# A language-model tower of five stages: set-up, token tower, transitions between stages put in another order

## The edit

- The folding of the attentions' weights is no longer a block of its own. Its pieces run inside the tower's set-up block: transposes in one PSUM bank (`pb[5]`) in place of eight, the part that needs no transpose (`plain`) while VectorE waits for `erstd`, the part that reads the bank (`turned`) before it waits for `exTp`. ScalarE issues the tower's loads in the same block.
- The buffers `gel` are cleared by POOL in the set-up, not by VectorE at the start of the rounds.
- Rounds and logits belong to the same block as the set-up. The first messages and the products of the logits wait on `hm` by count.
- First attention: three loads go before POOL's other clears; the later stages' rows are turned and their columns made ahead of the pipeline; the pads of `va` come inside it.
- First mixture: the gate is in three pieces, and its softmax stands ahead of the first tile.
- Steps of the second attention that stand between steps of the first mixture are put half a block to a block earlier; the last stage's first steps stand between the second attention's last ones.

```diff
 def chunk_tower(nc, a, h_out, K, later, T, attention):
+        gel = [sb(f"gel{b}", [P, WIN + 1, NCH // 4]) for b in range(4)]
+        aw = attention(ctx, pb[5])
         with nc.Block() as block:
...
+                aw.sync(sp)
                 later.loads(sp)
...
+                aw.gpsimd(pool)
...
                 nc.gpsimd.tensor_tensor(est[:, 2, :], est[:, 1, :], K.mhalf[:, 0:1].broadcast_to([P, KJ]), ALU.pow) \
                     .then_inc(sem("erstd"), 1)
+                for g in gel:
+                    nc.gpsimd.memset(g[:, :, :], 0.0).then_inc(sem("gel0"), 1)
...
+                aw.vector(dve)
...
                 dve.sem_inc(sem("evar"), 1)
+                aw.plain(dve)
                 dve.wait_ge(sem("erstd"), 1)
...
                 dve.sem_inc(sem("exn"), 1)
+                aw.turned(dve)
                 dve.wait_ge(sem("exTp"), 1)
...
             def _(act):
+                T.loads(act)
...
             def _(pe):
+                aw.identity_made(pe)
                 pe.wait_ge(sem("loaded"), T.n_loads)
                 nc.tensor.transpose(pb[0][:, 0:NR], vrow[:, :], ident[0:NR, 0:NR]).then_inc(sem("vcolp"), 1)
+                aw.tensor(pe)
                 pe.wait_ge(sem("exn"), 1)
...
+                aw.bank_read(pe)
                 for c in range(2):
                     pe.wait_ge(sem("g1"), c + 1)
...
-        tower_rounds(nc, sem, pb, K, ...)
-        tower_logits(nc, sem, pb, K, ...)
+            tower_rounds(nc, block, sem, pb, K, ...)
+            tower_logits(nc, block, sem, pb, K, ...)

 # tower_rounds
-    with nc.Block() as block:
...
-                pe.wait_ge(sem("hm"), n + 1)
+            pe.wait_ge(sem("hm"), n + 1 if n >= NB else min(NB, 2 * n + 2))
...
-            for g in gel:
-                nc.vector.memset(g[:, :, :], 0.0).then_inc(sem("gel0"), 1)
             dve.wait_ge(sem("gel0"), NB)

 # tower_logits
-    with nc.Block() as block:
...
         for b in range(NB):
+            pe.wait_ge(sem("hm"), 4 * NB - NB + b + 1)
             nc.tensor.matmul(pb[b][:, :], bcw[:, :], hm[:, b * W:(b + 1) * W],

 # drain: a step can also be named
-    for k, last in steps:
+    for k, last, stage in steps:
+        if (k, stage) in beside:
+            beside.pop((k, stage))()

 # attention0, POOL
                 nc.gpsimd.memset(feat4[:, :, :], 0.0).then_inc(sem("feat0"), 1)
                 pool.wait_ge(sem("feat0"), 1)
+                for p in range(AHEAD):                      # AHEAD = 3
+                    load(p)
                 for u in range(4):
                     nc.gpsimd.memset(kst[u][:, :, :], 1.0).then_inc(sem("ones"), 1)
 # attention0, VectorE: the clears of va (pads) leave the head for {2: pads}
-                in_order(ORDER0["DVE"], stages, NPR, {2: lambda: later.columns(dve, tchunk), 3: lambda: later.scales(dve),
+                later.columns(dve, tchunk)
+                in_order(ORDER0["DVE"], stages, NPR, {2: pads, 3: lambda: later.scales(dve),
 # attention0, PE
-                in_order(ORDER0["PE"], stages, NPR, {0: lambda: later.turned(pe, tchunk), 1: lambda: later.products(pe, tchunk)})
+                later.turned(pe, tchunk)
+                in_order(ORDER0["PE"], stages, NPR, {1: lambda: later.products(pe, tchunk)})

 # ffn0: PE (VectorE and ScalarE alike: the gate's softmax ahead of the first tile)
+        gate.tensor(pe)
         att.turn_bias(pe)
+        gate.tensor_spread(pe)
         turn(0)
-        gate.tensor(pe)
+        gate.tensor_corr(pe)
 # ffn0: steps of the second attention, SP / POOL / VectorE / ScalarE / PE
+            if b == NBLK - 2:
+                advance(ahead, 3)
             if b == NBLK - 1:
-                advance(ahead, 5)
+                advance(ahead, 2)
...
+            if b == NBLK - 4:
+                advance(ahead, 2)
             if b == NBLK - 3:
-                advance(ahead, 2)
-            if b == NBLK - 2:
                 advance(ahead, 1)
+            if b == NBLK - 1:
+                advance(ahead, 3)
...
-                if p == 1 and b == NBLK - 2:
+                if p == 1 and b == NBLK - 3:
                     advance(ahead, 2)
-                if p == 1 and b == NBLK - 1:
-                    advance(ahead, 1)
-                if p == 2 and b == NBLK - 1:
-                    advance(ahead, 2)
+                if p == 3 and b == NBLK - 2:
+                    advance(ahead, 3)
...
-                if b == NBLK - 1:
-                    advance(ahead, (1, 1, 2, 1)[p])
+                if b >= NBLK - 2:
+                    advance(ahead, ((0, 0, 1, 1), (2, 0, 1, 1))[b - NBLK + 2][p])
...
-                if b == NBLK - 1:
-                    advance(ahead, 1)
+                if b >= NBLK - 2:
+                    advance(ahead, ((0, 0, 1, 1), (1, 0, 1, 1))[b - NBLK + 2][p])
         third(NBLK - 1, NPAIR - 1)
-        advance(ahead, 1)

 # last_three: SP, VectorE, ScalarE, PE
-                drain(steps, {33: lambda: f1.early_loads(sp)})
+                drain(steps, {32: lambda: f1.early_loads(sp)})
-                drain(steps, {33: next(last)})
+                drain(steps, {32: next(last), (34, ("finish", 1)): next(last)})
-                drain(steps, {34: next(last)})
+                drain(steps, {(34, ("E2", 0)): next(last), (34, ("E1", 1)): next(last)})
-                drain(steps, {34: next(last), 35: next(last)})
+                drain(steps, {34: next(last), (35, ("T1", 1)): next(last)})
```

More of the change, by code:

```diff
@@ L129, in tower_inputs, with chunk_tower @@
     return T
-def chunk_tower(nc, a, h_out, K, later, T):
+def chunk_tower(nc, a, h_out, K, later, T, attention):
     rows = T.rows
@@ L362, with tower_rounds @@
 }
[L365 removed]
+def tower_rounds(nc, block, sem, pb, K, icnt, vc, mw1, w21, uw1, uw2c, b2c, cent, identD, bu1, hm, gel, sb):
     NB, W = 4, NCH // 4
@@ L530, in tower_logits, with _, message, update_own @@
-def tower_logits(nc, sem, pb, K, vc, bcw, TTc, wl, OH, Tl, vTs, frow, hm, xf, viota, h_out, sb):
+    @block.tensor
+    def _(pe):
+        def message(n):
+            b = n % NB
+            pe.wait_ge(sem("hm"), n + 1 if n >= NB else min(NB, 2 * n + 2))
+            nc.tensor.matmul(pb[2 * b][:, :], mw1[:, 0, :], hm[:, blk[b]], start=True, stop=True) \
+                .then_inc(sem("ownp"), 1)
+            nc.tensor.matmul(pb[2 * b + 1][:, :], mw1[:, 1, :], hm[:, blk[b]], start=True, stop=True) \
+                .then_inc(sem("msgp"), 1)
+        def update_own(n):
+            b = n % NB
+            pe.wait_ge(sem("own"), n + 1)
+            nc.tensor.matmul(pb[2 * b][:, :], uw1[:, 0, :], hm[:, blk[b]], start=True, stop=False)
+        def update_agg(n):
+            b = n % NB
+            pe.wait_ge(sem("agg"), n + 1)
+            nc.tensor.matmul(pb[2 * b][:, :], w21[:, :], gel[b][:, 0, :], start=False, stop=True) \
+                .then_inc(sem("updp"), 1)
+        def centre(n):
+            b = n % NB
+            pe.wait_ge(sem("added"), n + 1)
+            nc.tensor.matmul(pb[2 * b + 1][:, :], cent[:, :], hm[:, blk[b]], start=True, stop=False)
+        def second(n):
+            b = n % NB
+            pe.wait_ge(sem("unit"), n + 1)
+            nc.tensor.matmul(pb[2 * b + 1][:, :], uw2c[:, :], tmp[b][:, :], start=False, stop=True) \
+                .then_inc(sem("resp"), 1)
+        def variance(n):
+            b = n % NB
+            pe.wait_ge(sem("square"), n + 1)
+            for k in range(W // P):
+                last = nc.tensor.matmul(pb[2 * b][:, k:k + 1], tmp[b][:, k * P:(k + 1) * P], K.onesD[:, 0:1],
+                                        start=True, stop=True)
+            last.then_inc(sem("varp"), 1)
+        def spread(n):
+            b = n % NB
+            pe.wait_ge(sem("diag"), n + 1)
+            nc.tensor.matmul(pb[2 * b][:, :], K.onesD[:, :], tmp[b][:, :], start=True, stop=True) \
+                .then_inc(sem("rsp"), 1)
+        chains("PE", {"message": message, "update_own": update_own, "update_agg": update_agg,
+                      "centre": centre, "second": second, "variance": variance, "spread": spread})
@@ new lines, in _, with sums, power, diag @@
+    @block.gpsimd
+    def _(pool):
+        def sums(n):
+            g = gel[n % NB]
+            step = Chain(pool, sem("poolc"), 2 * n)
+            pool.wait_ge(sem("pairs"), n + 1)
+            for d in range(1, 3):
+                step(nc.gpsimd.tensor_tensor(seqs(g[:, 0, :])[:, :, d:], seqs(g[:, 0, :])[:, :, d:],
+                                             seqs(g[:, d, :])[:, :, d:], ALU.add))
+            nc.gpsimd.tensor_tensor(seqs(g[:, 0, :]), seqs(g[:, 0, :]),
+                                    icnt[:, :].unsqueeze(1).broadcast_to([P, SB, CPS]), ALU.mult) \
+                .then_inc(sem("agg"), 1)
+        def power(n):
+            b = n % NB
+            pool.wait_ge(sem("eps"), n + 1)
+            nc.gpsimd.tensor_tensor(rcol[b][:, 1, :], rcol[b][:, 0, :],
```

(198 more changed lines are left out.)

468 lines of the change are left out of this document (125 added, 343 removed).

## The computation

```python
h = _L0_tok_ref(x, ...)            # chunks of 8 tokens, 128 wide:
    #   local = h + mlp(ln(emb + pos)); summ = local.mean over a chunk @ pool_w + pool_b
    #   3 rounds: messages from the 5 nearest chunks (gelu, mean), update (gelu), layernorm
    #   logits = ln(local + bc(hmsg)) @ head_w                        -> (16384, 64)
h = h + _L0_attn_ref(_layernorm(h), w_qkv, w_proj, b_proj, rel_bias)  # 64-token windows, 8 heads of 8
h = h + _L0_ffn_ref(_layernorm(h), ...)
    #   feat = mean over the batch; w = softmax(feat @ Wr + br)       # the gate: needs all of h
    #   y = sum over 8 experts of w[e] * (relu(bn(relu(bn(x W1)) W2)) Wo)
h = h + _L1_attn_ref(_layernorm(h), qkv_w, qkv_b, proj_w, proj_b, rpb_table)
h = h + _L1_ffn_ref(h, ...)        # layernorm, top 2 of 8 experts, gelu
```

## Baseline

| | before |
|---|---|
| median of 3 runs | 2010.94 us (2008.2 to 2020.08) |
| the profiled execution | 2007.83 us |
| its span | 2005.8 us |
| PE busy | 1650.4 us (82%) |
| DVE busy | 1405.9 us (70%) |
| ACT busy | 925.4 us (46%) |
| POOL busy | 808.9 us (40%) |
| chain that ended last | PE 39%, DVE 15%, issue 3%, DMA 2% |

### Profiler output for the unedited kernel

The page is one execution under the profiler, slowest core; times in us unless marked ns, Lnnn a source line. Parts: engine busy times, 40 slices in busy tenths (PEclk is TensorE's granted clock), DMA queues, the critical chain, the costliest instruction groups (busy, mean ns, idle before and its releaser), DMA issues.

```text
span 2005.8 us, 46841 instructions
## 1 busy us (share of the span) xinstructions
PE 1650.4 (82%) x18592; PEld 812.9 (41%) x18592; DVE 1405.9 (70%) x3447; ACT 925.4 (46%) x1322; POOL 808.9 (40%) x1041
## 2 busy tenths in 40 slices
PE   2878883777777857989869999999998789999997
PEld 1534452445544533434324444444444322222222
DVE  3466484777778844666479999999998356665664
ACT  0045101444444523545437777777676444444443
POOL 0058344677777743433334334333442122222220
PEclk9889895899999988989959999999999889999999
DMA  3000012555555521111133333333334000000000
GB/s 72 1 0 0 16 69 66 158 157 158 151 152 157 166 56 22 37 33 39 46 109 111 112 112 112 107 105 110 98 110 110 8 12 22 22 22 21 22 17 16
DMA packets 166635, 146.17 MB, mean 73 GB/s; under 512 B 92127, under 2 KB 145554, under 8 KB 166418
## 3 DMA queue, kind: packets, MB, share of 16 engines
q1 hardware_dynamic: 152724, 132.47, 23.3%
q0 software_dynamic: 9216, 9.50, 1.8%
q10 hardware_dynamic: 4478, 1.22, 0.3%
HBM read 70.72 MB, written 71.31 MB: 71 GB/s over the span
## 4 chain that ended last, share of the span: by engine, by line
PE 39%; DVE 15%; issue 3%; DMA 2%; ACT 1%; POOL 1%; SPq 1%; DVEq 0%; POOLq 0%
PE wide L2629 6%; DVE a_mx L913 6%; PE back L2656 6%; PE back L1128 4%; PE wide L2298 3%; PE wide L2286 3%; PE wide L2311 3%; DVE wide L910 2%; PE wide L2639 2%; PE wide L1093 2%; DMA a_qst<-slots 2%; DVE a_m L926 2%; PE wide L1061 1%; PE wide L1101 1%; DVE f_act L2512 1%
## 5 line engine op out<-in xcount | busy, mean ns | idle before, releaser
L913 DVE TENSOR_REDUCE a_mx<-wide 128x4 f32<-128x1024 f32 x256 | 309.4, 1219 | 10.7 <-PE wide L1061 6.2
L996 ACT ACTIVATE a_pr<-wide 128x1024 f32<-128x1024 f32 x256 | 262.2, 1024 | 107.9 <-PE wide L1108 66.3
L2512 DVE TENSOR_TENSOR f_act<-f_act,wide 128x1024 f32<-128x1024 f32 x128 | 156.1, 1219 | 127.1 <-ACT f_act L2571 104.2
L2571 ACT ACTIVATE f_act<-wide,w_f1b 128x1024 f32<-128x1024 f32 x128 | 139.5, 1116 | 63.6 <-PE wide L2629 63.4
L821 POOL TENSOR_TENSOR a_parts<-a_rest,a_parts 128x512 bf16<-128x512 f32 x32 | 36.8, 1150 | 319.4 <-ACT a_parts L970 319.4
L2194 DVE SCALAR_TENSOR_TENSOR f_act<-wide,f_nt,f_gate 128x512 f32<-128x512 f32 x128 | 90.2, 746 | 84.4 <-PE wide L2298 84.3
L1128 PE MATMUL back<-a_pr,a_va 128*32 128x256 f32 x2048 | 143.0, 398 | 6.5 <-DVE a_hout L946 6.4
L2629 PE MATMUL wide<-f_xT,w_f1w 64*128 64x512 f32 x512 | 147.1, 652 | 0.0
L2656 PE MATMUL back<-f_act,w_f1w 128*64 128x512 f32 x512 | 138.1, 618 | 0.4 <-DVE f_act L2512 0.4
L1061 PE MATMUL wide<-a_kst,a_qst 48*128 48x256 bf16 x1024 | 103.8, 284 | 41.8 <-DMA a_qst<-slots 27.7
L2248 ACT ACTIVATE f_act<-wide,f_t,f_s 128x512 f32<-128x512 f32 x128 | 92.7, 774 | 80.4 <-PE wide L2286 80.4
(11 more groups left out here) (423 smaller groups left out, 3592.4 us busy)
## 6 DMA issues: line engine op xcount, KB each, us to landing
slots<-a_parts SPq DMA_DIRECT2D x128, 192.0 KB, 3.9
a_kst<-slots SPq DMA_DIRECT2D x128, 192.0 KB
a_qst<-slots SPq DMA_DIRECT2D x128, 192.0 KB
slots<-a_parts SPq DMA_DIRECT2D x128, 128.0 KB, 3.0
slots<-a_parts SPq DMA_DIRECT2D x128, 64.0 KB, 2.8
f_hin<-h_attn SPq DMA_DIRECT2D x32, 256.0 KB, 3.2
h_tower<-lg SPq DMA_DIRECT2D x16, 256.0 KB, 2.0
a_hin<-h_tower POOLq DMA_DIRECT2D x32, 128.0 KB, 5.6
```

Of the source, the lines that this page charges most:

```text
L913: nc.vector.tensor_reduce(mx[g % 2][:, t, :, 2 * c:2 * c + 2], f, AX.X, ALU.max) \
L996: nc.scalar.activation(pr[g % 2][:, s, :, :].rearrange("p h n -> p (h n)"), banks(tchunk), ACT.Exp).then_inc(sem("p"), 1)
L2512: nc.vector.tensor_tensor(act2[e % 2][:, :, :], act1[e % 2][:, :, :], pg[:, :, :], ALU.mult) \
L2571: nc.scalar.activation(act1[e % 2][:, :, :].rearrange("p q n -> p (q n)"), ph[e % 2][:, :, :].rearrange("p q n -> p (q n)"), ACT.Gelu, bia ...
```

## Timing with the edit

Faster: a run takes 2.6% less time than it did.

The changed kernel took 1955.04 us (median of 4 runs, 1951.49 to 1961.26) against 2009.57 us for the kernel before (4 runs). The ratio is 0.9742, 95% interval 0.9716 to 0.9768: 54.5 us by the medians. The profiled execution took 1961.26 us (span 1959.4), the slowest of the four, so the two traces stand 46.4 us apart, not 54.5.

What follows compares the result with a forecast made beforehand. The prediction took waits at six seams between stages to bound the gain, work inside stages being the same. Its terms summed to 54 us, a little less for overlap: 1962 us, range 1942 to 1985.

Steps and rivals of the forecast that it cites:

- a little where seams overlap: Over all seams: the total is a little less than the 54 us sum where seams overlap, giving 1962 us.
- Set-up: Tower's start: the copy of vcol follows the loads, about 13 us earlier; less 3 us for the folding, 10 us won.
- the price of the folding inside the chain: Tower's set-up: 6 us of VectorE folding goes into two shorter waits of the chain; 3 us taken as paid.
- the way to the other side: Early second-attention steps stall the last feed-forward matmuls, POOL's clears slow VectorE's set-up: some 60 us eaten, 2015 us.
- Rounds: Set-up to first neighbour sum: without barrier and four VectorE clears, only about 2 us are needed; 9 us won.
- Logits: Before the logits: VectorE idled 6.80 us for a barrier and four products that can run as each block ends; 6 us won.
- First attention: Its start: the load goes ahead of POOL's clears, and column work leaves the gap between the first two tiles; 7 us.
- Gate: First mixture's start: the spread ran behind the first norm; the softmax now runs during the first load; 8 us.
- Second attention: Its filling, with 12.86 us in which POOL waits, starts half a block to a block earlier; an estimated 10 us.
- Last stage: Second attention to last stage: routing begins before the last attention tiles end; 4 us.

Runs made afterwards that it cites:

- the tower's part alone: Changed kernel's set-up, rounds and logits (folding inside, POOL's clears, one block), attentions and mixtures of the kernel before: 1984.88 us against 2008.94, ratio 0.9861.
- the other seams alone: Changed kernel's seams from the first attention on, with the tower of the kernel before: 1979.97 us against 2008.94, ratio 0.9833.

## Review

### Why the prediction was right, and which of its terms were not

The prediction was 1962 us (1942 to 1985), from a sum of 54 us of waiting taken out at the seams between stages; the kernel took 1955.04 us, 54.5 us less than before. The main cause is as it said: the work is unchanged (TensorE busy 1650.4 and 1651.0 us), and the waits at the seams are 47.3 us shorter in two traces that end 46.4 us apart. The clock does not make it: 0.929 of full speed was granted over the whole execution before and 0.936 after, but the stages between the seams kept their lengths within 0.7 us. With the tower's part alone the kernel took 1984.88 us, 24.1 less than the kernel before beside it; with the other seams alone 1979.97, 29.0 less; together 53.1, so the seams add up. (Of the 24.1 us, 5.5 came from a first attention that ran shorter with unchanged code; by the seams alone the parts won 17.3 and 31.7.) The prediction took some 5 us off its 54, "a little where seams overlap"; no overlap shows.

Its terms, seam by seam, in the two traces:

- Set-up, 10 us said, 5.9 won. The tower's first copy of loaded data did come 13.3 us earlier. The step that failed is the price of the folding inside the chain, 3 us: it was 6.1 us. With POOL's clears of the neighbour buffers moved out of its way the copy behind the folding came 3.9 us earlier, and 4.1 with these clears given back to VectorE, so those 3.9 us were VectorE's copies standing behind POOL's clears, and the folding itself cost 2.2. The prediction named POOL's clears only as part of the way to the other side, and gave them no time in the sum. A further 1.3 us went in the rest of the set-up, which took 53.1 us before and 53.6 to 54.9 in the seven other traces, the longest but one with the tower's code of before: the change need not be the cause.
- Rounds, 9 us said, 10.1 won. It named a barrier and four clears; with the clears given back to VectorE and no barrier there, the first neighbour sum came 11.5 us behind the set-up's last copy, 11.9 before and 1.8 in the changed kernel. The clears were the cost; the barrier added 0.4 us to them.
- Logits, 6 us said, 2.3 won. The step that failed: that three of the four products "run as each block ends". Their waits allow it, but TensorE runs in its order, and all four stand behind the rounds' last matmuls: the first starts at 201.93 us with its input ready at 183.1. With two of the four mean products moved ahead of the last block's product the logits ended only 0.5 us earlier, within what runs of the same logits differ by. That the first products put ahead of the rounds' last matmuls would win the rest was not tried.
- First attention, 7 us said, 7.1 won up to its first scores, but not as said. Its first statistics were to come earlier and came 5.0 us later, counted from the logits' end, as one copy of VectorE stood 8.58 us behind POOL's clears; with these clears, of the key buffers, put behind the first norm it took 0.18 us and the statistics came 6.3 us earlier, 1.2 ahead of before: the net of the earlier load, the moved pads and the column work that now stands ahead of them. The 12.2 us won from the statistics to the first scores outweigh the loss. By the order of the code they come from the column work, which no longer stands between the first two tiles, and from the pads; no run took these apart.
- Gate, 8 us said, 9.9 won, by the mechanism named: its spread starts 10.0 us after the features are complete, in place of 19.4.
- Second attention, 10 us said, 5.3 won. The step that failed is the size: between the last output of the first mixture and the first scores there were 7.65 us in all (1005.11 to 1012.76), of which 2.4 are left. The wait of POOL of 12.86 us that the term leaned on lies beside what follows the first scores; it shrank to 7.70, but from the first scores to the first matmul of the second pass over them (1012.76 to 1036.95 before, 972.54 to 996.58 after) both kernels take 24 us.
- Last stage, 4 us said, 6.8 won: its first expert matmul followed the last attention output by 7.2 us before, by 0.4 now.

These terms add to 47.3 us, and the stages between them lost 0.9: 46.4 us, the distance of the two traces. The medians lie 54.5 us apart; the profiled execution was the slowest of the changed kernel's four. The stages' own lengths differ from execution to execution whatever was changed, the first attention from 389.7 to 400.9 us over eight traces, and no run here says why; the granted clock does not (0.91 in the shortest and in the longest). So waits at the seams were the right place to look, the mechanism failed at three of them in part (the folding behind POOL's clears, the products of the logits, the first statistics), and the sum was right in size with two terms 4 us too large, one 5 too large, and three 1 to 3 too small; that these errors cancel is luck, and so in part is its nearness to the median.

### What to carry to other kernels

Look at the seams: in this kernel, of stages that are busy inside, 2 to 13 us could be won at each place where the next one starts, and these gains added up. Before taking a wait out, ask what stands ahead of the waiting instruction in its own engine's order, for that bounds the gain and not its semaphore. And clears handed to POOL belong where VectorE makes no copies: beside the copies, four of them cost 3.9 us at one place and stretched a copy to 8.58 us at another. With the clears moved away the copies took their usual time at both places, though at the second some 2 us were lost at POOL, whose other work then stood behind the clears.

### What the runs showed of the hardware that was not expected

- A VectorE copy may stand behind more than one of POOL's clears: copies of 0.2 us took 2.31 us (one clear of 2.27), 4.51 us (two) in another execution of the same code, and 8.58 us at the first attention, where it ended with the last of four clears in a row and, by the record, began 1.5 us ahead of the first. Copies beside POOL's DMA issues alone took 0.18 us, and one copy of 0.17 us kept that length beside a clear.
- A barrier between two blocks of all engines cost VectorE 0.4 us where it had clears to do behind it: 11.9 us from the last copy to the first sum with barrier and clears, 11.5 with the clears alone.
